# Selective scan over four layers: one B product per scan step, and du = delta x u taken from PSUM by VectorE

## Chip, core and metric

The kernel runs on one core of a Trainium2 chip. The metric is device time in microseconds, the median of three runs; lower is better. The engines are TensorE (PE, its weight loads PEld), VectorE (DVE), ScalarE (ACT), GpSimd (POOL) and SyncE (SP), which here issues every DMA.

## What is computed

Four layers with residuals work on an image batch x of 8 x 64 x 64 x 96 in fp32. A layer normalizes, projects to 2 x 192 channels, runs a depthwise convolution with SiLU, then a selective scan with 16 states per channel, and then gates (the first three normalize before that), projects back to 96 and adds. Layers 0 to 2 scan in four directions (two orders, forward and backward), layer 3 in one. The scan, which takes most of the time, is this, for each sequence of 4,096 positions:

```python
delta = softplus(dts + dt_proj_b)             # per channel and position
def step(h, inp):
    u_t, d_t, b_t, c_t = inp
    dA = exp(d_t[..., None] * A[None])        # decay, per channel and state
    h = dA * h + (d_t * u_t)[..., None] * b_t[:, :, None, :]
    y = einsum('bkdn,bkn->bkd', h, c_t)
    return h, y
ys = ys + Ds * u
```

## The kernel before

Each layer has three stages: `expand_stage` (projection and convolution), `scan_stage` and `merge_stage`. The change touches `scan_stage` alone, which runs four times. It cuts the sequences of a pair of images into chunks of 1,024 positions (`CH`). A loop body of the scan has two chunks, one forward and one backward where the layer has both. A chunk has three tiles of 128 channel rows. The three layers with four directions have 64 chunks each and the last has 16, so there are 208 chunks and 624 tiles.

A tile has 16 steps, and a step is one `tensor_tensor_scan` of 128 partitions x 1,024 positions on VectorE; the partitions are 4 states x 32 channels. Two steps make a unit, so a tile has units 0 to 7, and `h` is a ring of four units. For each unit the kernel needs:

- the decay exp(delta x A), by ScalarE (`decay_of`, L1130), from `delta4`, a copy of delta spread over the partitions by DMA;
- the product du x B. In units 2, 5 and 7 (`POOL_UNITS`) GpSimd makes it in SBUF (`multiply`, L1312), from rows of B that a DMA brought (`load_b`), and the decay goes into the two PSUM buffers `slot`. In the other five, TensorE spreads B's rows into PSUM (`fill_b`, L919) and VectorE multiplies (L1064); the decay stands in SBUF;
- the two scans on VectorE (L1087 or L1091);
- the gate h x C by GpSimd (L1291), 128 x 2,048;
- the sum over states by TensorE (`reduce`, L996) into `psy`, with D x u added once in a tile (L990). ScalarE copies `psy` to `ybuf` (`copy_y`, L1207) and a DMA stores it.

The softplus of the next tile is made in between, in an order written out by hand in the constants that end in `_AT`, which give steps (or, for SP, units) within a tile: TensorE projects dts (`project_delta`, L937), ScalarE makes the parts (`parts`, L1153 and L1154, then exp, log and a correction), TensorE adds them in `psc` (`add_up`, L956), ScalarE copies the sum to `delta` (`take_delta`, L1184), and GpSimd makes du (`delta_u`, L1304). DMAs spread `delta` and `du` over the partitions. In the first tile of a chunk TensorE also projects the next chunk's x (`project_x`, L927), and ScalarE copies that out (`copy_projected`, L1146).

Each engine works through its own program in order, held by semaphores. `h_ready` counts scans (it starts at `H_START` = 4). Before the change one fill and one product serve both steps of a unit: the fill goes to slot 0 and is released by the scan two before the unit's first; the product reads slot 0 twice, writes both slots, and so waits for the scan just ahead of it on its own engine:

```python
dve.wait_ge(sem["h_ready"], C0 * STEPS + (2 * v + H_START))
dve.tensor_tensor(slots[:, ::-1, :], du4[j % DU_RING][:, ::-1, 1:],
                  slots[:, 0:1, :].broadcast_to((P, 2, CH)), ALU.mult)
```

## Time and profile before

| | |
|---|---|
| median of 3 runs | 35,480.57 us (35,474.87 to 35,480.98) |
| the profiled execution: time, span | 35,494.41 us, 35,492.3 us |
| VectorE busy | 32,715.3 us, 92% of the span |
| GpSimd busy | 30,722.6 us, 87% |
| TensorE busy | 25,552.7 us, 72% |
| ScalarE busy | 19,066.4 us, 54% |
| TensorE's granted clock, share of 2.4 GHz | 0.837 |

The shares are means over stages with different limits. All of the scan's instructions carry the lines named above, so each can be looked up by its line. In the lists in order of time a line merges neighbours of one kind, with their count behind the x; what stands in brackets is the idle time ahead of the first and what ended it.

### The profile page before, as it was taken

The numbers are of one execution on the slowest core, as the hardware profiler recorded it, in microseconds if no ns is written. First come the engines' busy times: TensorE is split into PE (matmuls) and PEld (weight loads), VectorE is DVE, ScalarE is ACT, GpSimd is POOL, SyncE is SP. The second block draws the span as 40 slices with busy tenths as digits, with TensorE's granted clock in tenths as the row PEclk, the third lists the DMA queues.
The fourth block names the chain that finished last, engine by engine and source line by source line (L and its number), as shares of the span: only waits on it lengthen the run. The fifth ranks groups of instructions, "written<-read, shape, count | busy, mean of one in ns | idle before, by whom it ended". The sixth has DMA issues, their size and how long they took to land. (4 is left out here: it accounts for less than half of the span.)

```text
span 35492.3 us, 317452 instructions
## 1 busy us (share of the span) xinstructions
PE 25552.7 (72%) x72136; PEld 7774.6 (22%) x72136; DVE 32715.3 (92%) x14737; ACT 19066.4 (54%) x23309; POOL 30722.6 (87%) x7768
## 2 busy tenths in 40 slices
PE   6777777777766777777777766777777777766776
PEld 2222222222222222222222222222222222222222
DVE  6999999999976999999999986999999999985995
ACT  5555555555534555555555534555555555544553
POOL 1999999999961999999999961999999999972996
PEclk8888888888888888888888888888888888887888
DMA  5666666666674666666666664666666666675666
GB/s 170 175 176 175 176 176 176 176 176 177 176 217 155 177 177 177 176 177 177 177 177 176 176 208 164 174 176 176 176 176 177 176 177 177 176 207 178 176 177 187
DMA packets 2407103, 6321.11 MB, mean 178 GB/s; under 512 B 701776, under 2 KB 873680, under 8 KB 2395856
## 3 DMA queue, kind: packets, MB, share of 16 engines
q1 hardware_dynamic: 2405328, 6305.89, 67.0%
q14 instruction: 1693, 13.87, 0.1%
q8 instruction: 82, 1.34, 0.0%
HBM read 2904.96 MB, written 764.47 MB: 103 GB/s over the span
## 5 line engine op out<-in xcount | busy, mean ns | idle before, releaser
L1291 POOL TENSOR_TENSOR h<-h,c 128x2048 f32<-128x2048 f32 x4992 | 20766.6, 4180 | 261.9 <-DVE h L1091 165.8
L1091 DVE TENSOR_TENSOR_SCAN h<-decay,state,slots 128x1024 f32<-128x1024 f32 x6240 | 14307.0, 2336 | 126.3 <-ACT state L1235 12.4
L996 PE MATMUL psy<-h,t_fold 128*32 128x512 f32 x40000 | 10436.1, 672 | 4.6 <-POOL h L1291 4.6
L1130 ACT ACTIVATE decay<-delta,na 128x1024 f32<-128x1024 f32 x6248 | 7127.0, 1149 | 2985.8 <-DVE h L1091 2673.9
L1087 DVE TENSOR_TENSOR_SCAN h<-slots,state,made 128x1024 f32<-128x1024 f32 x3744 | 8554.2, 2328 | 132.1 <-ACT slots L1130 131.0
L1312 POOL TENSOR_TENSOR made<-du,b 128x2048 f32<-128x2048 f32 x1872 | 7821.6, 4178 | 676.8 <-DMA b<-bcdram 676.8
L919 PE MATMUL slots<-bc,pick 96*128 96x512 bf16 x6248 | 2328.0, 461 | 7926.1 <-DVE h L1087 6871.9
L1064 DVE TENSOR_TENSOR slots<-du,slots 128x2048 f32<-128x2048 f32 x3120 | 7165.4, 2297 | 700.8 <-PE slots L919 298.6
L1130 ACT ACTIVATE slots<-delta,na 128x1024 f32<-128x1024 f32 x3744 | 4173.5, 1116 | 4990.3 <-DVE h L1091 4988.7
L996 PEld LDWEIGHTS psy<-h,t_fold 128*32 128x32 f32 x40000 | 2201.8, 120 | 7758.5 <-issue 7507.4
L1304 POOL TENSOR_TENSOR du<-delta,u 128x1024 f32<-128x1024 f32 x628 | 1477.0, 2352 | 2260.1 <-ACT delta L1184 2260.1
L919 PEld LDWEIGHTS slots<-bc,pick 96*128 96x128 bf16 x6248 | 371.3, 101 | 10723.2 <-DVE h L1087 8571.5
L1138 ACT COPY state<-h 128x2 f32<-128x2 f32 x4992 | 931.8, 187 | 2308.5 <-DVE h L1091 1353.7
L956 PE MATMUL psc<-relu,t_ident 128*128 128x512 f32 x2512 | 1922.6, 911 | 9.2 <-ACT ex L1154 9.2
L927 PE MATMUL psc<-u,wx 128*96 128x512 f32 x2544 | 1654.5, 788 | 237.0 <-DMA bdt<-in_bdt 236.4
L990 PE MATMUL psy<-u,dd 128*128 128x512 f32 x2496 | 1753.0, 843 | 0.0
L1184 ACT COPY delta<-psc 128x1024 f32<-128x1024 f32 x628 | 637.8, 1016 | 1552.0 <-PE psc L956 1552.0
L956 PE MATMUL psc<-log,t_ident 128*128 128x512 f32 x2512 | 1411.9, 691 | 55.4 <-ACT log L1167 55.4
L937 PE MATMUL psc<-dts,wdt 32*128 32x512 f32 x2512 | 1436.6, 696 | 0.9 <-ACT dts L1218 0.9
L956 PE MATMUL psc<-excess,t_ident 128*128 128x512 f32 x2512 | 1181.9, 592 | 0.0
L956 PE MATMUL psc<-ex,t_ident 128*128 128x512 f32 x2512 | 1180.4, 592 | 0.0
L1747 POOL TENSOR_TENSOR tn<-tn,zc 128x1536 f32<-128x1536 f32 x96 | 347.0, 3615 | 959.5 <-ACT tn L1615 922.7
(119 smaller groups left out, 19140.2 us busy)
## 6 DMA issues: line engine op xcount, KB each, us to landing
delta<-delta SPq DMA_DIRECT2D x10048, 128.0 KB, 2.6
du<-du SPq DMA_DIRECT2D x10048, 128.0 KB, 3.0
b<-bcdram SPq DMA_DIRECT2D x7520, 128.0 KB, 2.8
c<-bcdram SPq DMA_DIRECT2D x6720, 128.0 KB, 2.9
u<-useq SPq DMA_DIRECT2D x212, 1536.0 KB, 6.9
yseq<-ybuf SPq DMA_DIRECT2D x624, 512.0 KB, 2.9
useq<-ready SPq DMA_DIRECT2D x84, 2048.0 KB, 6.6
ya<-yseq SPq DMA_DIRECT2D x288, 512.0 KB, 4.9
```

The source lines that it names most:

```text
L919: mm = pe.matmul(slot[0][:, cols], pick[:, rows_of, :], bc[q % 2][:, cols], start=True, stop=True)
L927: mm = pe.matmul(psc[0:96, HALF[a]], wx[q][:, s, :], u[q][:, s, HALF[a]], start=(s == 0), stop=(s == TILES - 1))
L956: mm = pe.matmul(psc[:, HALF[a]], T["ident"][:, :], (relu, log, excess, ex)[term][:, HALF[a]], start=(term == 0), stop=(term == 3), skip_g ...
L990: pe.matmul(psy[:, cols], dd[q][:, t, :], u[q][:, t, order][:, cols], start=False, stop=False, skip_group_check=True)
L996: mm = pe.matmul(psy[rows, cols], T["fold"][:, :], h[v % H_RING][:, c, cols], start=(v % QUADS == 0), stop=(v % QUADS == QUADS - 1), skip_ ...
L1064: dve.tensor_tensor(slots[:, ::-1, :], du4[j % DU_RING][:, ::-1, 1:], slots[:, 0:1, :].broadcast_to((P, 2, CH)), ALU.mult)\
L1087: dve.tensor_tensor_scan(out, slot[s % 2][:, order], made[p % MADE_RING][:, s % 2, order], first, ALU.mult, ALU.add).then_inc(sem["h_ready ...
L1091: dve.tensor_tensor_scan(out, decay[s % DECAY_RING][:, order], slot[s % 2][:, order], first, ALU.mult, ALU.add).then_inc(sem["h_ready"], 1)
L1130: act.activation(dst, delta4[j % DELTA_RING][:, s % 2, :], ACT.Exp, scale=na[q][:, k:k + 1])\
L1291: pool.tensor_tensor(both[:, :, 0:CH], both[:, :, 1:], c4[g][:, order].unsqueeze(1).broadcast_to((P, 2, CH)), ALU.mult)\
L1304: pool.tensor_tensor(du[:], delta[:, 1:], u[q][:, t, :], ALU.mult).then_inc(sem["du_ready"], 1)
L1312: pool.tensor_tensor(made[k % MADE_RING][:], du4[j % DU_RING][:, :, 1:], b4[k % B_RING][:].unsqueeze(1).broadcast_to((P, 2, CH)), ALU.mult)\
```

## The change

One product per step takes the place of one per unit. `fill_b` fills the slot of its own step (s % 2), and TensorE issues the fills in pairs at odd steps, `FILL_LAG` = 2 ahead. A product waits for its fill alone. `slots` becomes two tensors.

`delta_u` goes from GpSimd's program to VectorE's, ahead of unit 5, and reads the sums in `psc` instead of `delta`; TensorE now waits for `du_ready` too before it writes `psc` again, and ScalarE no longer waits for it before it writes `delta`.

The halves of the positions go to different partitions of `psy` and the pair of a quad to its bank, so four matmuls of a `reduce` write four different groups of 32 partitions; D x u follows; y is stored by two DMAs. On SP's queue B's rows are issued ahead of C's. Several constants of the order move.

```diff
 POOL_UNITS, POOL_LEAD = (2, 5, 7), 2
 H_RING, DECAY_RING, DELTA_RING, DU_RING, B_RING, MADE_RING = 4, 3, 3, 2, 2, 2
-AHEAD, REDUCE_LAG = 2, 2
+AHEAD, FILL_LAG, REDUCE_LAG = 2, 2, 2
 FLAT = 2 * NS * CH // P
-DELTA_AT = (0, 1)
+DELTA_AT = (1, 1)
 PARTS_AT, EXP_AT, LOG_AT, CORRECTION_AT, TAKE_AT = 2, 3, 4, 5, 8
-SUM_AT = (4, 4, 5, 5, 6, 6, 7, 7)
+SUM_AT = (3, 3, 5, 5, 5, 5, 7, 7)
 COPY_Y_AT = 4
-XDBL_AT = [(0, 10), (0, 10), (0, 11), (0, 12), (0, 13), (0, 14)]
-SAVE_AT = [(0, 12), (0, 15)]
-HI_AT, REST_AT, MID_AT, LESS_MID_AT, LO_AT = (1, 9), (1, 10), (1, 11), (1, 12), (1, 13)
-DU_AT, Y_STORE = 4, 1
+XDBL_AT = [(0, 11), (0, 11), (0, 11), (0, 13), (0, 13), (0, 13)]
+SAVE_AT = [(0, 12), (0, 14)]
+HI_AT, REST_AT, MID_AT, LESS_MID_AT, LO_AT = (1, 10), (1, 11), (1, 12), (1, 13), (1, 14)
+DU_AT, Y_STORE = 5, 1
 SKIP_AT = 5
-DELTA_OUT_AT, DU_OUT_AT = (3, 4), (4, 7)
-LOAD_AT, ROWS_STORE_AT, FLAT_AT, SPLIT_STORE_AT, BC_AT = 2, 6, 8, 13, 15
+DELTA_OUT_AT, DU_OUT_AT = (3, 6), (4, 7)
+LOAD_AT, ROWS_STORE_AT, FLAT_AT, SPLIT_STORE_AT, BC_AT = 2, 8, 10, 16, 18
 def first_order(kind, natural, rows=(0, SIDE)):
...
-        slots = ctx.enter_context(nc.psum_tensor("slots" + W["tag"], [P, 2, CH], F32))
-        slot = [slots[:, j, :] for j in range(2)]
+        slot = [ctx.enter_context(nc.psum_tensor(f"slot{j}" + W["tag"], [P, CH], F32)) for j in range(2)]
...
-                    sp.dma_start(yseq[here, t], ybuf[:]).then_inc(sem["y_stored"], 16)
+                    halves = yseq[here, t].rearrange("(r p) (a f) -> a p r f", r=2, a=HALVES)
+                    for a in range(HALVES):
+                        sp.dma_start(halves[HALVES - 1 - a if backward(q) else a],
+                                     ybuf[2 * GROUP * a:2 * GROUP * a + 2 * GROUP, :].rearrange("p (r f) -> p r f", r=2))\
+                            .then_inc(sem["y_stored"], 16)
...
                     if new_c or new_b or n == DU_OUT_AT[1]:
                         sp.wait_ge(sem["gated"], C0 * UNITS + (v + 1 + REDUCE_LAG))
+                    if new_b:
+                        load_b(on_pool.index(v) + B_RING)
                     if new_c:
                         load_c(v + QUADS)
-                    if new_b:
-                        load_b(on_pool.index(v) + B_RING)
                     if n == DU_OUT_AT[0]:
                         sp.wait_ge(sem["du_ready"], C0 * TILES + (T_ + 2))
...
             @block.tensor
             def _(pe):
-                def fill_b(C0, v, first=False):
-                    body, v = v // BU, v % BU
-                    q = v // UNITS
-                    if v in on_pool:
+                def fill_b(C0, s, first=False):
+                    body, s = s // BS, s % BS
+                    q, t, n = place(s)
+                    if s // 2 in on_pool:
                         return
-                    S = (C0 + body * BODY_CHUNKS) * STEPS + 2 * v
-                    if v % UNITS == 0:
+                    S = (C0 + body * BODY_CHUNKS) * STEPS + s
+                    if t == 0 and n == 0:
                         pe.wait_ge(sem["bc_in"], (C0 + body * BODY_CHUNKS) * 16 + 16 * (q + 1))
                     if not first:
                         pe.wait_ge(sem["h_ready"], S + (H_START - 1))
-                    rows_of = batch_of(v) * QUADS + v % QUADS
+                    rows_of = batch_of(s // 2) * QUADS + s // 2 % QUADS
                     for cols in HALF:
-                        mm = pe.matmul(slot[0][:, cols], pick[:, rows_of, :], bc[q % 2][:, cols],
+                        mm = pe.matmul(slot[s % 2][:, cols], pick[:, rows_of, :], bc[q % 2][:, cols],
                                        start=True, stop=True)
                     mm.then_inc(sem["b_full"], 1)
...
                 def psc_free(A):
                     pe.wait_ge(sem["delta_ready"], A + 1)
+                    pe.wait_ge(sem["du_ready"], A + 1)
                 def add_up(A, term, a):
...
                         pe.wait_ge(sem["relu_ready"], A + 1)
                         pe.wait_ge(sem["abs_ready"], A + 1)
                     if term == 1 and a == 0:
+                        pe.wait_ge(sem["exp_ready"], A + 1)
+                    if term == 2 and a == 0:
                         pe.wait_ge(sem["log_ready"], A + 1)
-                    if term == 2 and a == 0:
+                    if term == 3 and a == 0:
                         pe.wait_ge(sem["excess_ready"], A + 1)
-                    if term == 3 and a == 0:
-                        pe.wait_ge(sem["exp_ready"], A + 1)
                     mm = pe.matmul(psc[:, HALF[a]], T["ident"][:, :],
-                                   (relu, log, excess, ex)[term][:, HALF[a]], start=(term == 0), stop=(term == 3),
+                                   (relu, ex, log, excess)[term][:, HALF[a]], start=(term == 0), stop=(term == 3),
                                    skip_group_check=True)
                     if term == 3 and a == HALVES - 1:
                         mm.then_inc(sem["summed"], 1)
...
                         q, t = v // UNITS % BODY_CHUNKS, v // TILE_UNITS % TILES
                         order = slice(None, None, -1) if backward(q) else slice(None)
-                        for cols in HALF:
-                            pe.matmul(psy[:, cols], dd[q][:, t, :], u[q][:, t, order][:, cols], start=False, stop=False,
-                                      skip_group_check=True)
-                    first = 2 * GROUP * (pair_of(v) % 2)
-                    for cols in HALF:
+                        for r in range(2):
+                            chans = slice(2 * GROUP * r, 2 * GROUP * r + 2 * GROUP)
+                            for a, cols in enumerate(HALF):
+                                pe.matmul(psy[2 * GROUP * a:2 * GROUP * a + 2 * GROUP, HALF[r]], dd[q][:, t, chans],
+                                          u[q][:, t, order][:, cols], start=False, stop=False, skip_group_check=True)
+                    bank = HALF[pair_of(v) % 2]
+                    for a, cols in enumerate(HALF):
                         for c in range(2):
-                            rows = slice(first + GROUP * c, first + GROUP * c + GROUP)
-                            mm = pe.matmul(psy[rows, cols], T["fold"][:, :], h[v % H_RING][:, c, cols],
+                            rows = slice(2 * GROUP * a + GROUP * c, 2 * GROUP * a + GROUP * c + GROUP)
+                            mm = pe.matmul(psy[rows, bank], T["fold"][:, :], h[v % H_RING][:, c, cols],
                                            start=(v % QUADS == 0), stop=(v % QUADS == QUADS - 1),
                                            skip_group_check=True)
                     mm.then_inc(sem["reduced"], 1)
...
                 remainder(0)
                 less_mid(0)
                 pe.wait_ge(sem["pick_in"], 16)
-                fill_b(0, 0, first=True)
+                for s in range(FILL_LAG):
+                    fill_b(0, s, first=True)
                 with pe.Fori(0, NC // BODY_CHUNKS) as i:
                     C0 = i * BODY_CHUNKS
                     for s in range(BS):
-                        if s % 2 == 0:
-                            fill_b(C0, s // 2 + 1)
+                        if s % 2 == 1:
+                            fill_b(C0, s - 1 + FILL_LAG)
+                            fill_b(C0, s + FILL_LAG)
                         q, t, n = place(s)
                         after = s // NS + 1
-                        if n in DELTA_AT:
-                            a = DELTA_AT.index(n)
-                            if a == 0 and t == 0:
-                                psc_free(C0 * TILES + s // NS)
-                            if a == 0 and t == 2:
-                                pe.wait_ge(sem["split_lo"], C0 + (q + 2))
-                            project_delta(C0 + (q + (t > 0)), after // TILES % BODY_CHUNKS, after % TILES, a)
+                        for a, at in enumerate(DELTA_AT):
+                            if n == at:
+                                if a == 0 and t == 0:
+                                    psc_free(C0 * TILES + s // NS)
+                                if a == 0 and t == 2:
+                                    pe.wait_ge(sem["split_lo"], C0 + (q + 2))
+                                project_delta(C0 + (q + (t > 0)), after // TILES % BODY_CHUNKS, after % TILES, a)
                         for j, at in enumerate(SUM_AT):
                             if n == at:
                                 add_up(C0 * TILES + after, j // HALVES, j % HALVES)
...
             @block.vector
             def _(dve):
-                def multiply(C0, body, v):
-                    dve.wait_ge(sem["b_full"], body * filled(BU - 1) + filled(v))
-                    dve.wait_ge(sem["h_ready"], C0 * STEPS + (2 * v + H_START))
-                    j = pair_of(v)
-                    if v % QUADS == 0 or v % QUADS == 1 and v - 1 in on_pool:
+                def delta_u(i, T_):
+                    q, t = T_ // TILES % BODY_CHUNKS, T_ % TILES
+                    dve.wait_ge(sem["delta_ready"], i * BODY_TILES + (T_ + 1))
+                    dve.wait_ge(sem["x_full"], i * (80 * BODY_CHUNKS) + 80 * (T_ // TILES + 1))
+                    if T_:
+                        for j in (2 * T_ - 2, 2 * T_ - 1):
+                            dve.wait_ge(du_in[j % DU_RING], i * DU_BODY + du_count(j))
+                    dve.tensor_tensor(du[:], psc[:], u[q][:, t, :], ALU.mult).then_inc(sem["du_ready"], 1)
+                def multiply(C0, body, s):
+                    q, t, n = place(s)
+                    count = by_vector(s)
+                    dve.wait_ge(sem["b_full"], body * by_vector(BS - 1) + count)
+                    j = pair_of(s // 2)
+                    if s // 2 % QUADS == 0 or s // 2 % QUADS == 1 and s // 2 - 1 in on_pool and s % 2 == 0:
                         dve.wait_ge(du_in[j % DU_RING], body * DU_BODY + du_count(j))
-                    dve.tensor_tensor(slots[:, ::-1, :], du4[j % DU_RING][:, ::-1, 1:],
-                                      slots[:, 0:1, :].broadcast_to((P, 2, CH)), ALU.mult)\
-                        .then_inc(sem["b_multiplied"], 2)
+                    dve.tensor_tensor(slot[s % 2][:], du4[j % DU_RING][:, s % 2, 1:], slot[s % 2][:], ALU.mult)\
+                        .then_inc(sem["b_multiplied"], 1)
                 def scan(C0, body, s, g):
                     q, t, n = place(s)
...
                 for j in range(H_RING):
                     dve.memset(h[j][:], 0.0).then_inc(sem["zeroed"], 1)
                 per_g = (2 if both_ways else 1) * NCH // BODY_CHUNKS
+                delta_u(0, 0)
                 with dve.Fori(0, G) as g:
                     with dve.Fori(0, per_g) as half:
                         body = g * per_g + half
                         C0 = body * BODY_CHUNKS
                         for v in range(BU):
+                            if v % TILE_UNITS == DU_AT:
+                                delta_u(body, v // TILE_UNITS + 1)
                             if v not in on_pool:
-                                multiply(C0, body, v)
+                                multiply(C0, body, 2 * v)
+                                multiply(C0, body, 2 * v + 1)
                             scan(C0, body, 2 * v, g)
                             scan(C0, body, 2 * v + 1, g)
...
                     act.wait_ge(sem["summed"], A + 1)
                     if i is not None:
-                        act.wait_ge(sem["du_ready"], A)
                         for j in (2 * T_ - 2, 2 * T_ - 1):
                             act.wait_ge(delta_in[j % DELTA_RING], i * DELTA_BODY + delta_count(j))
                     act.copy(delta[:, 1:], psc[:]).then_inc(sem["delta_ready"], 1)
...
-                    act.wait_ge(sem["y_stored"], C0 * (16 * TILES) + 16 * (T_ + 1))
+                    act.wait_ge(sem["y_stored"], C0 * (32 * TILES) + 32 * (T_ + 1))
-                    act.copy(ybuf[:], psy[:, order]).then_inc(sem["y_copied"], 1)
+                    act.copy(ybuf[:].rearrange("p (r f) -> p r f", r=2),
+                             psy[:].rearrange("p (r f) -> p r f", r=2)[:, :, order]).then_inc(sem["y_copied"], 1)
-                act.sem_inc(sem["y_stored"], 32)
+                act.sem_inc(sem["y_stored"], 64)
...
-                def delta_u(i, T_):
-                    pool.wait_ge(sem["delta_ready"], i * BODY_TILES + (T_ + 1))
-                    pool.tensor_tensor(du[:], delta[:, 1:], u[q][:, t, :], ALU.mult).then_inc(sem["du_ready"], 1)
...
-                delta_u(0, 0)
-                        if v % TILE_UNITS == DU_AT:
-                            delta_u(i, v // TILE_UNITS + 1)
```

## Rows read from the trace of the kernel before

**Rows 1.** Busy us (x instructions) of PE, PEld, DVE, ACT, POOL; granted clock, DMA

```profile
1500.00:9500.00 8000.00, 5885.67 (x16838) 1734.33 (x16836) 7792.19 (x3417) 4504.97 (x5599) 7775.97 (x1953) 0.84 0.69 176
12500.00:20500.00 8000.00, 5904.53 (x16898) 1732.91 (x16900) 7832.79 (x3436) 4530.90 (x5628) 7815.21 (x1963) 0.84 0.69 177
```

**Rows 2.** Instructions of VectorE in order of time, one tile (start us, us)

```profile
5047.37 2.30 DVE L1064 TENSOR_TENSOR slots<-du,slots 128x2048 f32<-128x2048 f32 x1 [0.19 <-DVE h L1087]
5049.70 4.58 DVE L1091 TENSOR_TENSOR_SCAN h<-decay,state,slots 128x1024 f32<-128x1024 f32 x2
5054.39 2.30 DVE L1064 TENSOR_TENSOR slots<-du,slots 128x2048 f32<-128x2048 f32 x1
...
5061.22 4.57 DVE L1087 TENSOR_TENSOR_SCAN h<-slots,state,made 128x1024 f32<-128x1024 f32 x2
...
5073.21 2.29 DVE L1064 TENSOR_TENSOR slots<-du,slots 128x2048 f32<-128x2048 f32 x1 [0.39 <-PE slots L919]
...
5096.30 2.30 DVE L1064 TENSOR_TENSOR slots<-du,slots 128x2048 f32<-128x2048 f32 x1 [0.19 <-DVE h L1087]
```

**Rows 3.** Waits, longest in total first: us, times, longest

```profile
SPq L781 <- POOL h L1291: 6125.4, 2189, 26.0
...
POOL made L1312 <- DMA b<-bcdram: 676.8, 208, 31.1
...
PE psc L927 <- DMA bdt<-in_bdt: 236.4, 158, 4.0
...
DVE h L1087 <- ACT slots L1130: 131.0, 130, 3.7
```

**Rows 4.** Instruction groups by shape: count, busy us, mean ns, idle before

```profile
L1291 POOL TENSOR_TENSOR h<-h,c 128x2048 f32<-128x2048 f32 x4992 | 20766.6, 4180 | 261.9 <-DVE h L1091 165.8 <-DVE h L1087 91.9
...
L1087 DVE TENSOR_TENSOR_SCAN h<-slots,state,made 128x1024 f32<-128x1024 f32 x3744 | 8554.2, 2328 | 132.1 <-ACT slots L1130 131.0 <-issue 0.7
...
L1064 DVE TENSOR_TENSOR slots<-du,slots 128x2048 f32<-128x2048 f32 x3120 | 7165.4, 2297 | 700.8 <-PE slots L919 298.6 <-DVE h L1087 152.9 <-issue 6.3
...
L1304 POOL TENSOR_TENSOR du<-delta,u 128x1024 f32<-128x1024 f32 x628 | 1477.0, 2352 | 2260.1 <-ACT delta L1184 2260.1
...
L937 PE MATMUL psc<-dts,wdt 32*128 32x512 f32 x2512 | 1436.6, 696 | 0.9 <-ACT dts L1218 0.9
...
L1410 DVE TENSOR_TENSOR xr<-xr,outp 96x512 f32<-96x512 f32 x128 | 81.6, 676 | 65.7 <-PE outp L1538 60.3 <-DMA xr<-x_t 5.3
...
L1410 DVE TENSOR_TENSOR xr<-xr,outp 96x256 f32<-96x256 f32 x128 | 44.9, 409 | 33.4 <-PE outp L1538 31.4 <-DMA xr<-x_t 2.1
```

**Rows 5.** Instructions of VectorE in order of time, merge stage

```profile
10368.72 2.38 DVE L1673 TENSOR_TENSOR total<-ya,yb 128x1024 f32<-128x1024 f32 x2
10370.98 1.32 DVE L1410 TENSOR_TENSOR xr<-xr,outp 96x512 f32<-96x512 f32 x2
```

**Rows 6.** Instructions of TensorE in order of time, same tile as rows 2

```profile
5052.11 0.60 PE L919 MATMUL slots<-bc,pick 96*128 96x512 bf16 x2 [1.58 <-DVE h L1091]
5052.64 1.98 PE L937 MATMUL psc<-dts,wdt 32*128 32x512 f32 x4
...
5063.61 1.03 PE L919 MATMUL slots<-bc,pick 96*128 96x512 bf16 x2 [5.43 <-DVE h L1087]
```

**Rows 7.** Instructions of ScalarE in order of time, same tile

```profile
5054.66 1.12 ACT L1153 ACTIVATE relu<-psc,bdt 128x1024 f32<-128x1024 f32 x1
5055.67 1.11 ACT L1154 ACTIVATE ex<-psc,bdt 128x1024 f32<-128x1024 f32 x1
5059.11 1.12 ACT L1130 ACTIVATE slots<-delta,na 128x1024 f32<-128x1024 f32 x1 [2.32 <-DVE h L1091]
...
5062.20 1.10 ACT L1130 ACTIVATE slots<-delta,na 128x1024 f32<-128x1024 f32 x1
```

**Rows 8.** Busy time by stretch, as rows 1, two stretches of 3 us

```profile
5064.00:5067.00 3.00, 3.00 (x6) 1.35 (x5) 2.90 (x2) 3.00 (x4) 2.69 (x2) 0.50 0.20 84
5052.00:5055.00 3.00, 2.89 (x8) 0.92 (x10) 2.90 (x3) 1.69 (x3) 3.00 (x1) 1.00 0.58 167
```

More of the change, by code:

```diff
@@ L637, in place @@
         return s // STEPS, s // NS % TILES, s % NS
-    def filled(v):
-        return v + 1 - sum(w <= v for w in on_pool)
     def by_vector(s):
@@ L887, in _ @@
                             chunk_work(i, C0, v)
-                sp.wait_ge(sem["y_stored"], 16 * (NC * TILES + 2))
+                sp.wait_ge(sem["y_stored"], 32 * (NC * TILES + 2))
                 sp.wait_ge(sem["x_full"], 80 * (NC + 1))
@@ L1128, in decay_of @@
                         act.wait_ge(sem["h_ready"], S + (H_START - DECAY_RING + 1))
-                        dst = decay[s % DECAY_RING][:]
-                    act.activation(dst, delta4[j % DELTA_RING][:, s % 2, :], ACT.Exp, scale=na[q][:, k:k + 1])\
+                        dst = decay[s % DECAY_RING]
+                    act.activation(dst[:], delta4[j % DELTA_RING][:, s % 2, :], ACT.Exp, scale=na[q][:, k:k + 1])\
                         .then_inc(sem["decay_ready"], 1)
```

5 lines of the change are left out of this document (removed).

## Prediction

> **What bounds the kernel now.** I read the busy time by stretch first, because the page's shares are means over three kinds of stage. Inside the scan [rows 1] VectorE is busy 15,625 of 16,000 us and GpSimd 15,591: 97.7% and 97.4%, too close for the shares to say which of them sets the pace. A tile has 21 VectorE instructions (16 scans, 5 products), so 3,417 + 3,436 of them are 326.3 tiles, and a tile takes 49.03 us. There are 4,992 / 8 = 624 tiles [rows 4], 30.6 ms of the span.
>
> The list in order of time of one tile [rows 2] is read next, for the gaps between VectorE's instructions. Two scans in a row take 4.57 us where two single ones would take 2 x 2.328 [rows 4]: the second starts 0.086 us before the first is recorded as done. That is not so around the products. A product at 5047.37 ends at 5049.67 and its scan starts at 5049.70; the pair ends at 5054.28 and the next product starts 0.11 us later, elsewhere 0.19, held by VectorE's own `h`. So VectorE's chain runs through its own semaphores. From 5047.37 to 5096.30 are 48.93 us, of which 0.28 is one wait for PE's fill (0.39 against the usual 0.11). Undisturbed, a tile takes 48.65 us; the mean has 0.38 of stalls on top.
>
> The waits come last [rows 3], with the idle columns of the groups [rows 4]. GpSimd's gates wait for VectorE's scans, 165.8 and 91.9 us in all; no wait of VectorE names GpSimd. In the lists VectorE waits for itself, for PE's fills, and for ScalarE's decays in units whose product GpSimd made (131.0 us in 130 places, about 1 us each). VectorE sets the pace; GpSimd is a hair behind it.
>
> **The change, part by part.**
>
> *Products.* A product of 2,048 costs 2.297 us. Between 256 and 512 columns a product that reads PSUM grows from 409 to 676 ns [rows 4], 1.043 ns a column, so half of it costs 2.297 - 1.068 = 1.229 us. The nearest row of 1,024 columns gives two in 2.38 us [rows 5], 1.23 each with the overlap. Ten in the place of five.
>
> *Waits of the products.* Both products of a unit now stand ahead of both scans, so what a scan reads was finished one instruction earlier, and the wait for `h_ready` is gone. I take the overlap of 0.086 at every border, as two products in sequence show it too (10368.72 + 2.38 is 0.12 past the next start, [rows 5]).
>
> *du.* On VectorE, 1,024 columns with one input from PSUM: 676 + 512 x 1.043 = 1.21 us by [rows 4], 1.229 as the products; I take 1.22. VectorE's tile is then 12.29 + 1.22 + 16 x 2.328 = 50.76 us, less 27 overlaps of 0.086 (2.32): 48.44 us, against 48.65 now. The du costs nearly all that the waits give back. GpSimd loses one instruction of 2.352 us a tile [rows 4], which is worth nothing while VectorE is ahead of it. The DVE queue's new waits (for `delta_ready`, the last tile's spreads and u) have the unit-5 scans behind them; `delta` is copied at step 8 and du made ahead of step 10, a unit of 6.8 us (two products, two scans) between them, so I cost them at nothing; without that cover the lateness would pass through in full. TensorE's new wait for `du_ready` stands at step 11 behind a fill that waits for scan 11, which VectorE starts after du; nothing either.
>
> *B first.* The wait of GpSimd for B, 676.8 us [rows 3], is at most what this could give. Of a GpSimd that has 2.35 us to spare in each tile, it gives nothing. SP's second y store and the moved spreads issue behind waits for the gates of 6,125 us; also nothing.
>
> *Fills.* The second fill of a unit can start only when the scan ahead is done, and runs beside the first product. A fill starts some 0.06 us after the scan that frees it and takes 0.60 us, or 1.03 after PE stood idle for 5.4 us, where the granted clock is 0.50, 1.2 GHz [rows 6, 8]. The second product wants it 1.229 - 2 x 0.086 = 1.06 us after the scan's end. At the full clock it is in time, at the lower one some 0.03 late: 5 a tile, partly slow, 0.05 us with the wait's own start. The price is this small only while PE is free at that moment. What follows a fill starts 0.53 us behind its start [rows 6], so the added fills are some 2.7 us a tile of an engine that is idle over a quarter of the time [rows 1].
>
> *The projection of delta.* This is the stall I forecast. Before, its two halves stood at steps 0 and 1, the first behind a fill that scan 0 frees. Now both stand at step 1, behind a fill that scan 1 frees. From that fill to relu there are 5054.66 - 5052.11 = 2.55 us [rows 6, 7]. So relu starts 0.06 + 2.55 = 2.61 us after scan 1's end, where now it starts 5054.66 - 5054.28 = 0.38 after it. ScalarE then has relu and abs (2.12 us) ahead of the unit-2 decay at 5059.11, and from that decay's start to the end of the next one are 5063.30 - 5059.11 = 4.19 [rows 7]. The second decay is ready 2.61 + 2.12 + 4.19 + 0.06 = 8.98 us after scan 1. VectorE wants it after two products and three scans less overlaps, 2 x 1.143 + 3 x 2.242 - 0.086 = 8.93. At the full clock that is 0.05 late. The four matmuls of the projection took 1.98 us at a granted clock of 1.00 [rows 6, 8]; at 0.50 they take about 1.7 more, all of it late. The mean clock of 0.84 [rows 1] puts a third of the time at the lower level, 0.55 us; the row's mean of 696 ns a matmul [rows 4] is nearer to the fast end, so I take 0.45. Bounds: 0 and 1.75. Term: 0.05 + 0.45 = 0.50.
>
> *The projection of x.* Once a chunk, 208 times, and released by scan 11 in place of 10: 2.24 us later. 158 times it already waits for x, 236.4 / 158 = 1.5 us [rows 3], so there it moves 0.74; the mean is (158 x 0.74 + 50 x 2.24) / 208 = 1.10. Where ScalarE's decay already stalls VectorE, 130 of 208, nothing hides it: 0.69 a chunk, 0.23 a tile. Bounds 0 and 0.75.
>
> *Sum.* 48.44 + 0.38 (stalls kept) + 0.05 + 0.50 + 0.23 = 49.60 us, 0.57 more than 49.03; times 624 is 356 us. On the profiled execution's 35,494 that is 35,850; its median stood 14 us lower, so **35,836 us**, 1.0% slower.
>
> **Rivals.**
>
> *The freed waits win.* If PE stays at its full clock at step 1 and x is no later, the tile is 48.44 + 0.38 + 0.05 = 48.87, 100 us less: 35,380. If PE's shorter folds also take away the stalls kept, down to 0.1, it is 35,190. This decides at the projection: with relu less than 2.6 us after scan 1, VectorE waits for nothing there. For it speaks L937's mean, by which PE is fast there most of the time; against it, that ScalarE's chain has no slack even then. 0.24, most of it near 35,380.
>
> *A wash.* The late terms come out at about 0.3 us: within 0.2%, which is about what a measurement of this kernel can tell from no change. 0.15.
>
> *No overlap at the products.* If short instructions drain before the next, the 2.32 us are lost: 50.76 + 0.38 = 51.14, 2.11 more a tile, 36,800. The gaps between scans and between products speak against it [rows 2, 5]. 0.04. The Trainium skill has such a rule (VectorE: DVE Perf Modes, "The DRAIN you can't avoid"): the next operation waits until the pipe is empty whether or not semaphores stand between, so the number of operations is what to cut. By it this change, which adds six a tile, would land at that time; the trace's 0.086 before the recorded end does not agree, and the page itself lets an operation that is not held start earlier.
>
> *PE is late.* If PE is still in its sums of `psc` when scan 2v-1 ends (unit 3 has four of them now, eight instructions: 3.8 us at the full clock by the 1.98 for four, over 7 at half of it, in a unit of 6.8), the next fills are late by 2 us or more a tile: 36,700 and up. 0.05.
>
> **How the numbers follow.** The forecast has 0.52, with a range of its own from 35,600 to 36,250 (the late terms at 0.35 to 1.4 us). Faster 0.24, same 0.15, slower 0.52 + 0.09 = 0.61. The range of 8 in 10 leaves out the faster end of the first rival (about 0.08) and the last two (0.09): 35,260 to 36,350.
>
> **What would show it.** Right: no gap of VectorE around products but where PE's fill is late by under 0.1 us; products of 1.23 us; the second scan of unit 2 waiting for ScalarE's `slots`, in the tiles where the projection runs at 1.2 GHz; GpSimd below 95% with waits for VectorE; B's wait near zero without effect. Wrong: products over 1.3 us or with gaps of their own; a wait of VectorE for `delta` ahead of unit 5; PE busy to the end of unit 3; or unit 2 without any wait, which makes it faster.

## The result, and the profile after

The changed kernel takes **36,144.7 us** (median of 4, 36,134.3 to 36,201.8) where the kernel before took 35,480.8 (35,474.9 to 35,497.8): a ratio of 1.0189, with a 95% interval of 1.0173 to 1.0205. The sign is the forecast one and the time is inside the range, but the loss is 664 us, not 356. The profiled execution took 36,148.71 us with a span of 36,146.9.

The busy time by stretch, as [rows 1], first for the changed kernel:

```profile
1500.00:9500.00 8000.00, 5349.42 (x18761) 1417.46 (x18762) 7779.28 (x4319) 4404.28 (x5501) 7302.63 (x1760) 0.79 0.69 173
12500.00:20500.00 8000.00, 5342.45 (x18748) 1418.09 (x18748) 7768.53 (x4314) 4396.33 (x5491) 7291.00 (x1757) 0.79 0.69 172
```

A tile now has 27 VectorE instructions, so 4,319 + 4,314 are 319.7 tiles and a tile takes 50.04 us (before 49.03). VectorE is 97.2% busy, GpSimd 91.2% where it was 97.4%. The granted clock fell from 0.84 to 0.79.

The groups by shape and the waits that answer to [rows 4] and [rows 3]:

```profile
L1313 POOL TENSOR_TENSOR h<-h,c 128x2048 f32<-128x2048 f32 x4992 | 20852.9, 4179 | 2781.3 <-DVE h L1109 1808.7 <-DVE h L1105 951.3 <-DMA b<-bcdram 2.1
L1105 DVE TENSOR_TENSOR_SCAN h<-slot,state,made 128x1024 f32<-128x1024 f32 x3744 | 8593.1, 2332 | 507.4 <-ACT slot L1152 501.8 <-issue 2.3
L1083 DVE TENSOR_TENSOR slot<-du,slot 128x1024 f32<-128x1024 f32 x6240 | 7420.4, 1216 | 510.4 <-PE slot L920 438.9 <-issue 63.1
L1071 DVE TENSOR_TENSOR du<-psc,u 128x1024 f32<-128x1024 f32 x628 | 753.1, 1199 | 96.1 <-ACT delta L1205 96.1
```
```profile
POOL made L1323 <- DMA b<-bcdram: 2394.6, 4, 712.0
ACT relu L1175 <- PE psc L938: 1785.3, 628, 6.8
DVE h L1105 <- ACT slot L1152: 501.8, 508, 3.5
DVE slot L1083 <- PE slot L920: 438.9, 243, 38.4
DVE du L1071 <- ACT delta L1205: 96.1, 4, 25.5
```

Products and du cost what was forecast. ScalarE's relu waits for the projection of delta in every tile, 1,785 us in all. GpSimd's 208 waits for B are gone (the 4 left are the starts of the four scan stages), and it waits for VectorE instead, 2,760 us. VectorE's waits for ScalarE's decays went from 131.0 to 501.8 us. Its wait for du is only at the four starts.

VectorE in order of time, one tile, as [rows 2]:

```profile
5028.05 2.44 DVE L1083 TENSOR_TENSOR slot<-du,slot 128x1024 f32<-128x1024 f32 x2
5030.39 4.58 DVE L1109 TENSOR_TENSOR_SCAN h<-decay,state,slot 128x1024 f32<-128x1024 f32 x2
5034.89 2.33 DVE L1083 TENSOR_TENSOR slot<-du,slot 128x1024 f32<-128x1024 f32 x2
...
5048.46 4.58 DVE L1109 TENSOR_TENSOR_SCAN h<-decay,state,slot 128x1024 f32<-128x1024 f32 x2
5054.64 2.36 DVE L1083 TENSOR_TENSOR slot<-du,slot 128x1024 f32<-128x1024 f32 x2 [1.60 <-PE slot L920]
...
5061.40 1.20 DVE L1071 TENSOR_TENSOR du<-psc,u 128x1024 f32<-128x1024 f32 x1
5062.52 4.58 DVE L1105 TENSOR_TENSOR_SCAN h<-slot,state,made 128x1024 f32<-128x1024 f32 x2
...
5078.35 2.44 DVE L1083 TENSOR_TENSOR slot<-du,slot 128x1024 f32<-128x1024 f32 x2
```

No gap stands behind the products: a pair starting at 5028.05 ends at 5030.49, and its scans start at 5030.39. The one gap of this tile is 1.60 us ahead of unit 4. TensorE in the same tile shows why, with the granted clock of the same time (the last three columns of the second view are granted clock, DMA share and GB/s):

```profile
5046.25 1.03 PE L920 MATMUL slot<-bc,pick 96*128 96x512 bf16 x2 [1.63 <-DVE h L1105]
5047.08 3.62 PE L958 MATMUL psc<-ex,t_ident 128*128 128x512 f32 x4
5050.49 2.58 PE L958 MATMUL psc<-log,t_ident 128*128 128x512 f32 x4
5053.00 1.06 PE L1001 MATMUL psy<-h,t_fold 128*32 128x512 f32 x8
5053.99 1.04 PE L920 MATMUL slot<-bc,pick 96*128 96x512 bf16 x4
```
```profile
5046.00:5049.00 3.00, 2.75 (x5) 1.35 (x6) 3.00 (x4) 3.00 (x5) 2.73 (x1) 0.50 0.53 134
5049.00:5051.00 2.00, 2.00 (x3) 0.80 (x3) 2.00 (x2) 1.08 (x2) 2.00 (x2) 0.50 0.22 61
```

The eight matmuls of the sums start at 1.2 GHz, a granted clock of 0.50, and take 6.0 us, until unit 3's scans are over, and a fold still stands between them and the fills of unit 4. The other gaps of this stretch stand where the prediction put them. Ahead of unit 2, in the tile before, TensorE projects dts at the lower clock, 3.78 us, where the next tile took 1.98 at the full one:

```profile
4985.31 3.78 PE L938 MATMUL psc<-dts,wdt 32*128 32x512 f32 x4
...
5035.56 1.98 PE L938 MATMUL psc<-dts,wdt 32*128 32x512 f32 x4
```
```profile
4984.00:4989.00 5.00, 4.66 (x6) 1.29 (x6) 5.00 (x5) 0.19 (x1) 5.00 (x2) 0.50 0.93 220
5035.00:5038.00 3.00, 2.97 (x14) 0.94 (x14) 3.00 (x3) 0.61 (x2) 3.00 (x2) 1.00 0.88 201
```
```profile
4972.96 4.59 DVE L1105 TENSOR_TENSOR_SCAN h<-slot,state,made 128x1024 f32<-128x1024 f32 x2 [1.67 <-ACT slot L1152]
...
4992.53 2.35 DVE L1105 TENSOR_TENSOR_SCAN h<-slot,state,made 128x1024 f32<-128x1024 f32 x1 [1.40 <-ACT slot L1152]
4995.35 2.35 DVE L1105 TENSOR_TENSOR_SCAN h<-slot,state,made 128x1024 f32<-128x1024 f32 x1 [0.47 <-ACT slot L1152]
```

The first line of VectorE is unit 7 behind the projection of x; the other two are unit 2.

To have all gaps by place I took, from the records of all 624 tiles, the time from one VectorE instruction's recorded end to the next one's start, and added the usual overlap of 0.085 us. The unit is us a tile, the last column is the mean tile itself, and beside them stand the median time of each kernel and its difference to the changed kernel (the rows below the first are the experiments that follow):

| kernel | time | | unit 2 | unit 4, first product | unit 7 | others | tile |
|---|---|---|---|---|---|---|---|
| changed | 36,144.7 | | 0.43 | 0.47 | 0.47 | 0.32 | 50.06 |
| sums later | 36,051.3 | -93 | 0.47 | 0.01 | 0.45 | 0.57 | 49.88 |
| rows copied later | 35,824.7 | -320 | 0.60 | 0.27 | 0.06 | 0.30 | 49.58 |
| du on GpSimd | 35,197.5 | -947 | 0.57 | 0.03 | 0.45 | 0.24 | 48.53 |
| both of these two | 35,080.4 | -1,064 | 0.51 | 0.23 | 0.07 | 0.29 | 48.33 |
| folds of before | 35,940.4 | -204 | 0.21 | 0.35 | 0.35 | 0.48 | 49.75 |
| relu written twice | 36,069.2 | -76 | 0.45 | 0.00 | 0.38 | 0.71 | 49.92 |

The same records, sorted by the granted clock at the start of unit 3's sums, split the wait of unit 4 cleanly. In the changed kernel the sums start at the lower clock in 226 tiles, and each of these waits (0.30 us or more, 1.29 in the mean); in the other 398 no wait is over 0.01 us. The wait of unit 2 goes with the clock of the projection of delta in the same way: 2.05 us in the 100 tiles where the projection takes over 3.5 us, 0.01 in the 398 where it takes under 2.1, and 0.46 in the 126 between.

### The profile page after: what moved, and what is told of

Same layout as the page of the kernel before. It is cut to its first block and busy times, and to the rows that moved or that the text cites. A ratio compares the mean times of both kernels' runs of the same rounds, so it can differ in the third digit from the quotient of the medians.

```text
span 36146.9 us, 342702 instructions
## 1 busy us (share of the span) xinstructions
PE 23897.9 (66%) x80880; PEld 6691.1 (19%) x80880; DVE 33194.8 (92%) x18485; ACT 18974.7 (52%) x23309; POOL 29389.1 (81%) x7140
## 5 line engine op out<-in xcount | busy, mean ns | idle before, releaser
L1109 DVE TENSOR_TENSOR_SCAN h<-decay,state,slot 128x1024 f32<-128x1024 f32 x6240 | 14287.2, 2332 | 13.9 <-ACT state L1257 13.6
L920 PE MATMUL slot<-bc,pick 96*128 96x512 bf16 x12496 | 4769.1, 475 | 9942.8 <-DVE h L1105 8352.3
L1105 DVE TENSOR_TENSOR_SCAN h<-slot,state,made 128x1024 f32<-128x1024 f32 x3744 | 8593.1, 2332 | 507.4 <-ACT slot L1152 501.8
L1083 DVE TENSOR_TENSOR slot<-du,slot 128x1024 f32<-128x1024 f32 x6240 | 7420.4, 1216 | 510.4 <-PE slot L920 438.9
L1001 PE MATMUL psy<-h,t_fold 128*32 128x512 f32 x40000 | 6049.6, 698 | 0.0
L1152 ACT ACTIVATE slot<-delta,na 128x1024 f32<-128x1024 f32 x3744 | 4157.0, 1113 | 3288.5 <-DVE h L1109 3288.2
L920 PEld LDWEIGHTS slot<-bc,pick 96*128 96x128 bf16 x12496 | 770.0, 102 | 14855.0 <-DVE h L1105 11520.4
L994 PE MATMUL psy<-u,dd 128*64 128x512 f32 x4992 | 1837.8, 878 | 0.0
L1001 PEld LDWEIGHTS psy<-h,t_fold 128*32 128x32 f32 x40000 | 946.9, 118 | 4328.1 <-issue 4321.8
L1175 ACT ACTIVATE relu<-psc,bdt 128x1024 f32<-128x1024 f32 x628 | 699.7, 1114 | 1785.3 <-PE psc L938 1785.3
```

Source lines behind the costliest of these rows:

```text
L920: mm = pe.matmul(slot[s % 2][:, cols], pick[:, rows_of, :], bc[q % 2][:, cols], start=True, stop=True)
L994: pe.matmul(psy[2 * GROUP * a:2 * GROUP * a + 2 * GROUP, HALF[r]], dd[q][:, t, chans], u[q][:, t, order][:, cols], start=False, stop=False ...
L1001: mm = pe.matmul(psy[rows, bank], T["fold"][:, :], h[v % H_RING][:, c, cols], start=(v % QUADS == 0), stop=(v % QUADS == QUADS - 1), skip_ ...
L1083: dve.tensor_tensor(slot[s % 2][:], du4[j % DU_RING][:, s % 2, 1:], slot[s % 2][:], ALU.mult)\
L1105: dve.tensor_tensor_scan(out, slot[s % 2][:, order], made[p % MADE_RING][:, s % 2, order], first, ALU.mult, ALU.add).then_inc(sem["h_ready ...
L1109: dve.tensor_tensor_scan(out, decay[s % DECAY_RING][:, order], slot[s % 2][:, order], first, ALU.mult, ALU.add).then_inc(sem["h_ready"], 1)
```

## The experiments

Each was timed in three rounds beside the kernel before on the same chip. Ratios, with their 95% intervals, are to that kernel, whose median was between 35,471.6 and 35,494.8 us in these rounds. An interval is some 60 us wide to either side, so differences below about 100 us between two variants are not clear of noise by time alone.

**The sums of unit 3 later.** Two of the four sums go to step 7.

```diff
-SUM_AT = (3, 3, 5, 5, 5, 5, 7, 7)
+SUM_AT = (3, 3, 5, 5, 7, 7, 7, 7)
```

> One change to the changed kernel: the two matmuls that add the logarithm go from step 5 to step 7 (SUM_AT 3,3,5,5,7,7,7,7). Theory (PE still in its four sums when unit 4's first fill is due): the stall ahead of unit 4's first product, 0.47 us a tile in the changed kernel's trace, falls under 0.1; 624 tiles x 0.4 = 250 us less, about 35,900. Rival (du on VectorE is the whole loss, 1.13 us x 624 = 705): the stall there is made good elsewhere and the time stays within 60 us of 36,145.

36,051.3 us (1.0166, 1.0149 to 1.0183), 93 less. The intervals overlap, so the gain itself is not clear of noise, and far from the 250 expected. The wait ahead of unit 4 is gone, so it hangs on these sums; but `delta` now comes later. VectorE's du waits for it in 134 tiles (and at the four starts), and of the 0.46 us a tile saved at unit 4 some 0.23 come back at unit 5:

```profile
DVE du L1071 <- ACT delta L1205: 158.7, 138, 25.5
```

**The projection of delta earlier.**

```diff
-DELTA_AT = (1, 1)
+DELTA_AT = (0, 0)
```

> One change to the changed kernel: both halves of the projection of delta go from step 1 to step 0, ahead of the pair of fills (DELTA_AT 0,0). Theory (ScalarE's chain hangs on this projection): the two waits of unit 2's scans for ScalarE, 0.43 us a tile, go; 0.4 x 624 = 250 us less, about 35,900, unless the projection at 1.2 GHz makes the fills of unit 1 late, which would show as a new stall ahead of unit 1's first product. Rival (du is the whole loss): within 60 us of 36,145.

36,852.9 us (1.0389, 1.0372 to 1.0407), 708 more. Unit 2 no longer waits, but TensorE is late with fills ahead of unit 1 (0.57 us a tile, in 387 of 624 tiles) and of unit 4 (1.37, in all of them):

```profile
DVE slot L1083 <- PE slot L920: 1280.9, 1015, 38.2
```

Ahead of unit 1 the moved projection itself stands in front of the fills. At unit 4 it is the clock again: the sums of unit 3 now start at the lower one in all 624 tiles, not in 226, and a matmul of the first group takes 1,059 ns in the mean:

```profile
L958 PE MATMUL psc<-ex,t_ident 128*128 128x512 f32 x2512 | 2268.0, 1059 | 0.0
```

The late projection is not cured by a move alone.

**The rows copied later.** ScalarE's first copy of the projected x goes behind the decay of unit 7.

```diff
-SAVE_AT = [(0, 12), (0, 14)]
+SAVE_AT = [(0, 13), (0, 14)]
```

> One change to the changed kernel: ScalarE copies the first half of the projected x at step 13 in place of step 12, behind the decay that unit 7's first scan reads (SAVE_AT 13, 14). Theory: the wait of unit 7's first scan, 1.40 us once a chunk or 0.47 a tile, goes; 0.45 x 624 = 280 us less, about 35,865. Rival (du is the whole loss): within 60 us of 36,145.

35,824.7 us (1.0099, 1.0082 to 1.0115), 320 less: unit 7's wait went from 0.47 to 0.06 us, which is 256 us of the 320. The other gaps moved too. The sums of unit 3 start at the lower clock in 126 tiles in place of 226, and unit 4's wait falls to 0.27, while unit 2's grows to 0.60.

**du back on GpSimd**, from `delta` in SBUF, ahead of unit 4 as before; all else as changed. TensorE no longer waits for du, and ScalarE does again.

```diff
-DU_AT, Y_STORE = 5, 1
+DU_AT, Y_STORE = 4, 1
...
-                    dve.tensor_tensor(du[:], psc[:], u[q][:, t, :], ALU.mult).then_inc(sem["du_ready"], 1)
...
+                    pool.tensor_tensor(du[:], delta[:, 1:], u[q][:, t, :], ALU.mult).then_inc(sem["du_ready"], 1)
```

> The changed kernel with du made by GpSimd from delta again, at unit 4, as before the change; all else as changed. Theory of the three stalls: VectorE loses 1.13 us of work a tile, but GpSimd's 48.2 us of work and the same stalls stay, so VectorE gets near 48.9 to 49.3 a tile and the time about 35,450 to 35,650. Rival (du is the whole loss): 705 us less, 35,440 or below, and the three stalls shrink with it. If GpSimd's pace binds, VectorE shows waits for made or for the fold.

35,197.5 us (0.9925, 0.9908 to 0.9941): 947 less than the changed kernel, and faster than before. By stretch:

```profile
1500.00:9500.00 8000.00, 5561.64 (x19348) 1442.23 (x19350) 7826.41 (x4289) 4528.45 (x5671) 7876.50 (x1980) 0.78 0.71 178
```

GpSimd is 98.5% busy, yet no wait of VectorE names its products. So the separate products with all moved steps gain 274 us, and du on VectorE, with the waits that go with it, costs 947. Its own time is 624 x (1.199 - 0.085) = 695. The late fills of unit 4 (0.47 against 0.03) are 275 more; unit 2's wait, which is longer here (0.57 against 0.43), takes 87 off. The sums of unit 3, by shape, in the changed kernel and in this one (mean ns of a matmul):

```profile
L958 PE MATMUL psc<-ex,t_ident 128*128 128x512 f32 x2512 | 1526.1, 740 | 0.0
...
L958 PE MATMUL psc<-log,t_ident 128*128 128x512 f32 x2512 | 1295.5, 641 | 0.0
```
```profile
L957 PE MATMUL psc<-ex,t_ident 128*128 128x512 f32 x2512 | 1226.3, 611 | 0.0
L957 PE MATMUL psc<-log,t_ident 128*128 128x512 f32 x2512 | 1185.9, 594 | 0.0
```

With du on GpSimd they run near the full clock: they start at the lower one in 36 tiles.

**du alone**: the kernel before, with only du made by VectorE from `psc`.

```diff
-                    pool.tensor_tensor(du[:], delta[:, 1:], u[q][:, t, :], ALU.mult).then_inc(sem["du_ready"], 1)
+                    dve.tensor_tensor(du[:], psc[:], u[q][:, t, :], ALU.mult).then_inc(sem["du_ready"], 1)
```

> The kernel before with only one part of the change: du made by VectorE from psc ahead of unit 5, TensorE waiting for du_ready. Theory (VectorE sets the pace, GpSimd's relief is worth nothing): each tile is longer by du's own 1.12 us, 624 x 1.12 = 700 us, about 36,170. Rival (GpSimd, 97% busy, was as much the bound, so that its 2.35 us pay the du back): within 200 us of 35,480.

36,035.6 us (1.0157, 1.014 to 1.0174), 556 more than before. Its own time is again some 695; part is paid back by the waits for decays, 131.0 us in [rows 3], of which 1.6 are left. 695 less 129 is 566, so next to nothing is left that GpSimd's relief could have given.

**Both**: du on GpSimd and the rows copied later.

> The changed kernel with du on GpSimd again and the first half of the projected x copied at step 13 (the two edits of e4_du_pool and e3_save together). Theory: the 0.45 us a tile that unit 7 waits go, but GpSimd, 98.5% busy in e4_du_pool, has 48.2 us of work in a tile of 48.5, so only about 0.2 us is left to take: 35,050 to 35,120, with waits of VectorE that end on GpSimd. Rival (the gains add): 35,198 - 320 = 34,880.

35,080.4 us (0.9889, 0.9872 to 0.9905): the fastest version of the study, 1.1% under the kernel before. The time is in the expected range, but not by the expected cause. GpSimd is 98.8% busy, and still no wait of VectorE in the scan names it (38 us in all name the folds, which follow its gates). Instead unit 4's wait is back, 0.23 us, with the sums of unit 3 starting at the lower clock in 130 tiles.

Set against the run with the rows copied later, this prices du once more. There du on VectorE costs 35,824.7 - 35,080.4 = 744 us, close to its own 695, and the sums start slow in about as many tiles with it (126) as without it (130). So the other 250 of the 947 are not a price of du as such: they come where the clock of unit 3's sums happens to differ.

**The folds of before.** The changed kernel with the two-group folds, D x u, copy and single store of y of before.

```diff
-                            rows = slice(2 * GROUP * a + GROUP * c, 2 * GROUP * a + GROUP * c + GROUP)
-                            mm = pe.matmul(psy[rows, bank], T["fold"][:, :], h[v % H_RING][:, c, cols],
+                            rows = slice(first + GROUP * c, first + GROUP * c + GROUP)
+                            mm = pe.matmul(psy[rows, cols], T["fold"][:, :], h[v % H_RING][:, c, cols],
```

> The changed kernel with the fold over states, D x u, the copy and the store of y as before the change (two partition groups at a time). Theory A (what counts at unit 4 is how much PE has to do ahead of its fill): PE's fold takes 1.9 us in place of 1.06, so the stall ahead of unit 4's first product grows from 0.47 us a tile, by up to 0.8: 36,300 to 36,600. Theory B (the stall comes from PE's clock, which fell from 0.84 to 0.79 because the shorter folds leave PE idle longer): the clock rises to 0.83 or more, the stalls of units 2 and 4 shrink: 35,800 to 36,000.

(The diff shows the folds alone.) 35,940.4 us (1.0131, 1.0114 to 1.0148), 204 less than the changed kernel, with *more* TensorE time:

```profile
1500.00:9500.00 8000.00, 6129.60 (x18213) 1711.87 (x18214) 7811.78 (x4339) 4432.53 (x5529) 7334.42 (x1768) 0.85 0.67 173
```
```profile
DVE h L1098 <- ACT slot L1145: 239.4, 398, 2.0
```
```profile
5002.91 1.91 PE L994 MATMUL psy<-h,t_fold 128*32 128x512 f32 x8
```

A fold of eight matmuls takes 1.91 us where it takes 1.06 in the changed kernel. TensorE is 77% busy in place of 67%, its granted clock is 0.85 in place of 0.79, the waits for decays halve, and the sums of unit 3 start at the lower clock in 138 tiles in place of 226. The shorter folds with what goes with them, which look free, cost time in this kernel; the copy and the store were not told apart from the folds.

**C first again**, in the kernel with du on GpSimd.

```diff
-                    if new_b:
-                        load_b(on_pool.index(v) + B_RING)
                     if new_c:
                         load_c(v + QUADS)
+                    if new_b:
+                        load_b(on_pool.index(v) + B_RING)
```

> The variant of e4_du_pool with C's rows ahead of B's in SP's queue again. GpSimd is near its bound there. Theory: GpSimd's waits for B come back (0.68 ms in all before the change, 1.1 us a tile), but only what exceeds its 0.3 us of slack a tile counts: 100 to 400 us more than 35,198. Rival (order in the queue is worth nothing): within 40 us of 35,198.

35,211.5 us (0.9923, 0.9906 to 0.994), 14 more than with B first: no difference. The waits for B did not come back:

```profile
POOL made L1320 <- DMA b<-bcdram: 122.9, 4, 30.9
```

B first is worth nothing, and is not what took away the 208 waits; which of the moved steps did is open.

**relu written twice**: the changed kernel with the first sum issued a second time on TensorE, which leaves the same values in `psc`.

```diff
+                    if term == 0:
+                        pe.matmul(psc[:, HALF[a]], T["ident"][:, :], relu[:, HALF[a]], start=True, stop=False,
+                                  skip_group_check=True)
```

> The changed kernel, with the first of the four sums of delta (relu into psc) issued twice by TensorE at step 3; the second overwrites the first with the same values, so PE has 1.7 us (at 2.4 GHz) of added work a tile in a stretch where it was idle ahead of unit 3. Clock theory (unit 4's fills are late because PE has fallen to 1.2 GHz by unit 3): the granted clock there rises and the stall ahead of unit 4's first product falls from 0.47 us a tile to under 0.25, 36,145 falls to about 36,000. Work theory (they are late because PE has too much to do): the stall stays or grows, 36,145 or more.

36,069.2 us (1.0163, 1.0146 to 1.018), 76 less, not clear of noise. The same sums as in the tile above now run at the full clock, as do those of every other tile (592 ns a matmul for both groups), and the wait ahead of unit 4 is gone:

```profile
5052.55 1.88 PE L958 MATMUL psc<-ex,t_ident 128*128 128x512 f32 x4
5054.27 1.88 PE L958 MATMUL psc<-log,t_ident 128*128 128x512 f32 x4
```
```profile
5053.00:5056.00 3.00, 3.00 (x8) 1.12 (x6) 3.00 (x3) 2.78 (x4) 3.00 (x1) 1.00 0.67 175
```

TensorE has more to do here and is late nowhere at unit 4, so it is the clock, and not the amount of work, that makes that wait. The added matmuls give back most of it, 0.34 us a tile ahead of unit 3.

**Both, with the folds of before.**

> The variant of e8_du_pool_save with the folds, D x u and the y store of before the change as well. If a warmer PE clears the stalls of units 2 and 4 (0.7 us a tile there), GpSimd's 47.9 us of work a tile is all that is left of the bound, against 48.33 now: 34,850 to 35,000. If the longer folds cost more than the clock gives, 35,100 or more.

35,213.9 us (0.9919, 0.9902 to 0.9935), 133 more than both without them (the intervals just touch), at a granted clock of 0.853. Unit 2's wait shrinks to 0.11 us, but TensorE's length is felt in units 0 (0.31), 4 (0.29) and 7 (0.31). Whether longer folds help depends on what else is on the path.

**du from SBUF**: on VectorE, but from `delta`.

```diff
-                    dve.tensor_tensor(du[:], psc[:], u[q][:, t, :], ALU.mult).then_inc(sem["du_ready"], 1)
+                    dve.tensor_tensor(du[:], delta[:, 1:], u[q][:, t, :], ALU.mult).then_inc(sem["du_ready"], 1)
```

> The changed kernel with VectorE reading delta in SBUF in place of the sums in PSUM for du (ScalarE waits for du again before it overwrites delta). Theory: two SBUF inputs cost VectorE more while GpSimd is at work, as the adds of the merge stage show (1,024 columns: 1.22 to 3.4 us); du goes from 1.20 to 2 us or more, 36,145 + 624 x 0.8 = 36,650 or more. Rival (the source makes no difference): within 60 us of 36,145.

36,083.1 us (1.0166, 1.0149 to 1.0183), 62 less, which is within noise: where du reads from hardly matters to the time. du takes 1.200 us here and 1.199 from PSUM. The two inputs in SBUF are felt by GpSimd, whose gate next to du takes 4.98 to 5.07 us in all 624 tiles in place of 4.18. In this tile du starts at 5007.20, 0.24 ahead of the second gate:

```profile
5002.21 4.17 POOL L1314 TENSOR_TENSOR h<-h,c 128x2048 f32<-128x2048 f32 x1
5007.44 4.98 POOL L1314 TENSOR_TENSOR h<-h,c 128x2048 f32<-128x2048 f32 x1 [1.06 <-DVE h L1109]
```

GpSimd has that much to spare here.

**A spare load on VectorE**, four small products ahead of unit 5 with du on GpSimd, to tell whether the load alone brings back the wait of unit 4.

```diff
+                                for r in range(4):
+                                    dve.wait_ge(sem["spared"], body * (4 * BODY_TILES) + (4 * (v // TILE_UNITS) + r + 1))
+                                    dve.tensor_tensor(spare[:], spare[:], spare[:], ALU.mult).then_inc(sem["spared"], 1)
```

> The kernel with du back on GpSimd, in which VectorE does four small products of 96 columns on a spare buffer ahead of unit 5, each waiting for the one before, in the place of du; nobody waits for them. By the 409 ns of the 256-column product in rows 4 and 1.043 ns a column, one is 0.24 us, and four with their waits some 1.1 us, like du. Theory (it is the load on VectorE): a cycle longer by 1.1 us alone brings back the late first product of unit 4 (0.47 us a tile in the changed kernel, 0.03 with du on GpSimd), so the time is near the changed kernel's: 36,000 to 36,200. Rival (it is where du's own waits stand, TensorE's wait for du before it writes psc above all): the load costs only itself, 624 x 1.1 = 690 us on 35,198, so 35,880 to 35,900 or less where the stalls of units 2 and 7 shrink in the longer cycle, and the first product of unit 4 stays on time.

41,582.0 us (1.1718, 1.1698 to 1.1739). The four took 10 us a tile, so it tells the two theories apart in no way; it shows something else. One tile, by tile name (shortest, median and longest ns) and in order of time on GpSimd:

```profile
L1115 DVE TENSOR_TENSOR spare<-spare x4: 258/2835/4098, 5004.9 to 5014.8; 128x96 f32<-128x96 f32 x4
```
```profile
5004.01 2.36 POOL L1318 TENSOR_TENSOR du<-delta,u 128x1024 f32<-128x1024 f32 x1
5006.31 4.20 POOL L1305 TENSOR_TENSOR h<-h,c 128x2048 f32<-128x2048 f32 x1
5010.47 4.17 POOL L1326 TENSOR_TENSOR made<-du,b 128x2048 f32<-128x2048 f32 x1
```

The first three end some 0.1 us after 5006.37, 5010.51 and 5014.64, the ends of the three GpSimd instructions beside them; the fourth, with GpSimd idle, takes 0.258 us. Each of the three ended only when the GpSimd instruction under way was done.

## Why the prediction was right or wrong

**What bounds the kernel: right.** VectorE sets the pace, and GpSimd's relief is worth next to nothing: it is 91% busy and waits for VectorE, and at 98.5% (du on GpSimd) the kernel is faster.

**Products, du, overlaps: right.** 1.216 and 1.199 us for the 1.229 and 1.22 forecast, with the overlap at nearly every border. The undisturbed tile is 10 x 1.216 + 1.199 + 16 x 2.332 - 27 x 0.085 = 48.38 us (forecast 48.44). The rival in which short instructions drain is refuted for these operations. The Trainium skill (VectorE: DVE Perf Modes, "The DRAIN you can't avoid") states that rule and, beside it, that a next op that is not held starts earlier; the trace agrees with the second, by 0.085 us at the borders.

**B first: right**, at 14 us, in the kernel with du on GpSimd. SP's other moves were not tried by themselves.

**The projection of delta: right.** 0.50 us forecast at unit 2, 0.43 measured, and it falls on the tiles in which the projection runs at 1.2 GHz.

**The projection of x: right.** The forecast's 0.23 came on top of what unit 7 already waited, the 131.0 us of [rows 3], 0.21 a tile, which stand in the 0.38 of stalls kept. So it expected 0.44 there, and 0.47 was measured.

**The fills: the step that failed.** Without unit 7's 0.21 the prediction kept 0.17 us of stalls and added 0.05, "this small only while PE is free at that moment": 0.22 in all. The waits for fills and other small ones came to 0.79: 0.47 at unit 4 and 0.32 elsewhere. The four sums in unit 3 were seen, but priced at all or nothing, as the rival in which PE is late, 2 us or more a tile, with a chance of 0.05. In the trace it is neither: 1.29 us in the mean of the 226 tiles whose sums start at 1.2 GHz, nothing in the others. "PE busy to the end of unit 3", one of the signs of being wrong, holds in the first kind. It should have been a term weighted by the clock, as the projection of delta was. The run with relu written twice shows the clock as the cause; the one with the sums later shows the place.

The sum then closes: 48.38 + 0.43 + 0.47 + 0.47 + 0.32 = 50.07, where the tile took 50.06 by the records and 50.04 by the stretches. Of the 0.47 over the forecast of 49.60, the fills are 0.57 and x 0.03, delta is -0.07 and the floor -0.06. One term, mis-sized, nearly doubled the loss; that the time still fell inside the range is owed to the range's width. (By its own terms the faster end of the first rival is 35,206, not 35,190; nothing hangs on it.)

**What du costs.** "The du costs nearly all that the waits give back" left the whole change at a loss by its stalls. Shown apart, the rest of the change gains 274 us with its stalls, and du costs 947 here, 556 in the kernel before and 744 with the rows copied later. Its own 695 are in each; the rest is waits that it fills (decays, in the kernel before) or that come with it (unit 4's). That those of unit 4 follow TensorE's clock at unit 3 is shown; what sets that clock when the sums start, 226 tiles slow in one kernel and 36 or 126 in the next, stays open.

## What to carry to other kernels

Work taken from an engine that waits and given to the one that sets the pace costs its full time, less what waits of that engine it happens to fill, however near to each other the two are in busy share: ask which one the waits name. Where TensorE's clock changes between its two levels within a loop, give every group of matmuls ahead of a tight hand-over both durations, and price the wait as the share of the slow ones. Moving a late step earlier or making TensorE's work shorter can cost time through the next fill or through the clock; try each step by itself. And before a forecast stall is added to stalls that are kept, ask which of the kept ones stand at the same place.

## What the runs showed of the hardware

- Eight fold matmuls into four groups of 32 partitions take 1.06 us at the full clock (in the changed kernel's list, 1.94 at the lower one, at 4989.02); in the run with the folds of before, into two groups at a time, they take 1.91 at a granted clock of 1.00 (5001 to 5005). The Trainium skill (TensorEngine Tiling (Array Packing), "Tiling Modes") lists four independent tiles for 128 x 32, which agrees.
- TensorE's mean granted clock in the scan was 0.84 in the kernel before, 0.79 in the changed one with its shorter folds, and 0.85 with the folds of before. In the changed kernel 226 of 624 tiles start unit 3's sums at 1.2 GHz, with the folds of before 138, with the first sum issued twice none, and with the projection of delta earlier all.
- A VectorE product with both inputs in SBUF and a GpSimd product got in each other's way, and the later one paid: 0.8 us on the gate where du started first; products of 0.258 us took up to 4.10 where GpSimd was first. The Trainium skill (SBUF — State Buffer, "Who interferes with whom") says that two SBUF inputs contend with GpSimd's reads and that the order of issue decides who is blocked; both runs agree. With du read from PSUM no GpSimd product of the changed kernel takes over 4.24 us.
